# The output stage's refilling fetch, issued ahead of a group's stores instead of behind them

**Trace summary.** The page is one execution under the profiler, slowest core; times in us unless marked ns, Lnnn a source line. Parts: engine busy times, 40 slices in busy tenths (PEclk is TensorE's granted clock), DMA queues, the critical chain, the costliest instruction groups (busy, mean ns, idle before and its releaser), DMA issues.

```text
span 1862.2 us, 65784 instructions
## 1 busy us (share of the span) xinstructions
PE 1686.2 (91%) x28528; PEld 850.1 (46%) x28528; DVE 1635.9 (88%) x2762; ACT 1201.0 (64%) x1221; POOL 813.0 (44%) x533
## 2 busy tenths in 40 slices
PE   5999999999999999999999999999999999666530
PEld 2555555555555555555555555555555554000000
DVE  5799999999999999999999999999999988999860
ACT  3566666666666666666666666666666664999860
POOL 3555555555555555555555555555555552000000
PEclk9999999999999999999999999999999999555555
DMA  8355555445544444455555544445444416999999
GB/s 177 93 139 138 138 138 134 118 133 133 138 131 133 131 132 129 137 138 138 138 138 137 136 124 130 130 136 146 93 93 93 93 26 228 344 423 423 423 422 380
DMA packets 99317, 316.72 MB, mean 170 GB/s; under 512 B 11072, under 2 KB 44224, under 8 KB 85760
## 3 DMA queue, kind: packets, MB, share of 16 engines
q1 hardware_dynamic: 99072, 312.88, 55.4%
HBM read 190.68 MB, written 122.16 MB: 168 GB/s over the span
## 4 chain that ended last, share of the span: by engine, by line
PE 82%; ACT 8%; DMA 4%; issue 1%; DVE 1%; POOL 0%; SPq 0%; POOLq 0%; DVEq 0%
PE conv L497 79%; ACT conv L707 5%; PE conv L509 3%; DMA X<-x_dram 2%; DMA out_dram<-X 2%; ACT X L715 1%; DMA XA<-in_x 0%; DVE X L1051 0%; POOL X L747 0%; ACT Y L715 0%; DVE wst L975 0%; PE conv L539 0%; ACT Tc L715 0%; ACT XL L715 0%; ACT F L715 0%
## 5 line engine op out<-in xcount | busy, mean ns | idle before, releaser
L497 PE MATMUL conv<-XH,wst 64*64 64x496 f16 (+3 forms) x18432 | 1034.6, 373 | 2.6 <-DVE wst L975 2.6
L497 PEld LDWEIGHTS conv<-XH,wst 64*64 64x64 f16 x18432 | 541.7, 107 | 474.0 <-issue 53.6
L747 POOL TENSOR_TENSOR X<-X,H 128x1024 f32<-128x1024 f32 x127 | 357.6, 2816 | 657.1 <-DVE H L897 657.1
L497 PE MATMUL conv<-XL,wst 64*64 64x496 f16 (+3 forms) x9216 | 534.2, 373 | 0.6 <-issue 0.4
L497 PEld LDWEIGHTS conv<-XL,wst 64*64 64x64 f16 x9216 | 274.0, 107 | 216.9 <-issue 3.3
L641 ACT ACTIVATE S<-conv,both 128x1024 f32<-128x1024 f32 x127 | 153.0, 1204 | 291.5 <-PE conv L497 290.7
L624 ACT ACTIVATE F<-conv,both 128x1024 f32<-128x1024 f32 x128 | 154.2, 1205 | 261.9 <-PE conv L497 261.9
L918 DVE SCALAR_TENSOR_TENSOR Y<-MB,Y 128x1024 f32<-128x1024 f16 x124 | 278.8, 2285 | 0.0
L738 POOL TENSOR_TENSOR XL<-XN,XH 128x1024 f16<-128x1024 f32 x128 | 270.7, 2137 | 6.9 <-ACT XH L616 6.9
L587 PE MATMUL conv<-MA,wst 32*128 32x512 f16 x256 | 129.6, 608 | 93.3 <-DVE X L1051 56.8
L892 DVE TENSOR_TENSOR Tc<-Tc,S 128x1024 f32<-128x1024 f32 x127 | 155.6, 1225 | 56.5 <-ACT Tc L642 56.0
(11 more groups left out here) (143 smaller groups left out, 1112.3 us busy)
## 6 DMA issues: line engine op xcount, KB each, us to landing
X<-in_x SPq DMA_DIRECT2D x128, 512.0 KB, 6.4
x_dram<-X SPq DMA_DIRECT2D x52, 1024.0 KB, 5.9
out_dram<-X SPq DMA_DIRECT2D x72, 512.0 KB, 16.2
XA<-in_x SPq DMA_DIRECT2D x128, 256.0 KB, 7.3
MB<-mask_dram SPq DMA_DIRECT2D x124, 256.0 KB, 4.0
X<-x_dram SPq DMA_DIRECT2D x24, 1024.0 KB, 17.3
Y<-x_dram SPq DMA_DIRECT2D x4, 1024.0 KB, 12.1
out_dram<-Y SPq DMA_DIRECT2D x8, 512.0 KB, 17.2
```

The lines of the kernel that those rows point to most:

```text
L497: last = mm(to, wst[rows_of(from_half), TAPS * wpart + tap, outs], source, start=(n == 0), stop=(n == len(PASSES) - 1))
L747: nc.gpsimd.tensor_tensor(at, at, pixels(H, h), ALU.add).then_inc(s["x1_ready"], 1)
```

**Timings so far.**

- Median of three runs: 1864.09 us
- Time of the profiled execution: 1864.01 us
- Its span in the profile: 1862.2 us
- TensorE busy: 1686.2 us (91%)
- VectorE busy: 1635.9 us (88%)
- ScalarE busy: 1201.0 us (64%)
- Read from HBM, written to HBM: 190.68 MB, 122.16 MB
- Issue to landing, x1 fetched into X, median: 17.3 us
- Issue to landing, a store out of X, median: 16.2 us
- SyncE's wait at line 455 for stores out of X, from 1550 us on: 49.4 us, 24 times
- Last work of a compute engine: a ScalarE ACTIVATE of 1.15 us that starts at 1814.01 us

**Computes.**

```python
# layer 0: group norm, 3x3 convolution to three gates, a recurrence over 64 steps
x = x + _L0_conv_ref(_gn(x), L0_conv_conv_w, L0_conv_conv_b, L0_conv_h0)
# layer 1: group norm, then a batch norm whose statistics run over all images
x = x + _L1_conv_ref(_gn(x))

# inside _L1_conv_ref, y = _gn(x); inv needs the sums over every image
m = y.sum(axis=1) != 0
inv = 1.0 / jnp.sqrt(var + EPS)
out = jnp.where(m[:, None, :, :], y * inv[None, :, None, None], y)
```

**Modification.**

`FETCH_LAG` goes from 3 to 2, and within a turn of the loop the fetch stands ahead of the stores. Before, the turn for group p issues its stores and then fetches into the buffer of group p - 3. Now it fetches into the buffer of group p - 2 and then issues the stores of group p. The first fetch thus comes ahead of the third group's stores instead of behind the fourth group's. The number of transfers, their sizes and every other engine's program are the same.

```diff
-FETCH_LAG = 3
+FETCH_LAG = 2
...
             for p in range(GROUPS):
-                put(p)
                 if 0 <= p - FETCH_LAG < GROUPS - KEPT:
                     fetch_x1(p - FETCH_LAG + KEPT)
+                put(p)
```

**Effect.** New time over old: 1.0185, so slower.

The changed kernel takes 1897.72 us (median of 4 runs, 1896.25 to 1902.39), beside 1863.39 us for the kernel before in the same comparison. The ratio is 1.0185, 95% interval 1.0173 to 1.0197: slower by 34 us, 1.8%. The forecast was 1861.5 us with a range up to 1868 us, so it missed on the slower side.

What follows compares the result with a forecast made beforehand. The prediction took the output stage to be bound by its DMA engines, fully busy at 424 GB/s from 1620 us. Its sum was 1864.1 - 2.6 (ramp) = 1861.5 us, range 1858.5 to 1868 us.

Steps and rivals of the forecast that it cites:

- The gain at the ramp: Output stage, 1597 to 1612 us: the earlier first refilling fetch brings back two thirds of 3.9 us, about 2.6 us.
- the depth: Output stage's 41 rounds: 2 MB queued, 5 us, outlast 3.4 us fixed costs; perhaps 0.2 us dry in a few.
- The rival of the prediction: Output stage: landing plus issue over 5 us, engines idle 0.25 us in 41 rounds, 1872 us; slower given 0.18.
- The last stretch: End of output stage: 20 stores follow each other without a fetch in either kernel, as before; no term in the sum.

Runs made afterwards that it cites:

- a control with 64 partitions and the same places in the output: Changed kernel, still two 64-partition stores per group, but each group goes to a contiguous 1 MB of the output, as with wide stores; 1894.69 us, ratio 1.0152.

**Why the prediction was wrong.**

The prediction named the limit rightly: the output stage is bound by DMA, and the bytes are the same. It forecast 1861.5 us; the kernel took 1897.72 us, 34 us more than the kernel before.

**The gain at the ramp** was put at 2.6 us, for a fetch issued about 6 us earlier. It was issued 5.3 us earlier (1596.18 instead of 1601.49 us), and the rate between 1597 and 1612 us rose from 314 to 338 GB/s, which is 0.9 us. The sign was right, the size was a third. The fetches that follow are held back by their own waits: from the fourth on each goes out later than before (1614.15 against 1612.01 us). And the ramp was taken as a time of engines not yet full, while the DMA share there was already 0.96 over those 15 us. The stores of 64 partitions were slow in themselves: their 4 KB packets between 1589.5 and 1601 us took 231 ns on average, in the full turns 159 ns.

**The step that failed was the depth.** The prediction held 2 MB of transfers behind the awaited store, 5 us at 424 GB/s, against fixed costs of 3.4 us, taken from a 1 MB store of the main stage that lands in 5.9 us, and saw 1.5 us to spare. That count lets 16 DMA engines finish as one. They do not. A stop put into the kernel before (after the last fetch SyncE waits until all that it issued has landed, and then goes on) showed them running out over about 5 us: their busy share fell 0.75, 0.74, 0.44, 0.33, 0.12 in successive microseconds. The changed kernel's own trace has the spread too: between 1640 and 1760 us the first and the last of the 16 landings of a fetch are 3.2 to 4.8 us apart, 4.0 us in the median. A store has landed only when its slowest engine is done, and by then the fastest are about 4 us further, nearly all of the 5 us that 2 MB gives them. The main cause of the measured outcome is this: 2 MB behind each awaited store do not keep the engines fed. The turns ran at 367 instead of 423 GB/s, 24 us of the 38 us between the two profiled spans. That it is the depth is shown: with half a megabyte more (the fetch issued between a group's two stores) the turns were back at 422 GB/s and the kernel took 1872.59 us, and with 4 MB (lag 3, fetch still ahead of the stores) it took 1864.27 us, no different from the kernel before.

By the Trainium skill, DMA: Bandwidth & Descriptors, section "Why a DMA increments its semaphore by 16 and not by 1", the up to 16 engines of a transfer finish independently, and only the full count says that all data has landed. The stop agrees: SyncE went on at 1813.38 us, just after the last of the 16 landings at 1813.32 us, and 5 us after the first at 1808.39 us.

That the spread uses up the depth fits three traces. With 2.5 MB, 6.2 us of work, the landings of a fetch are 3.1 to 3.6 us apart and the turns are full. With 2 MB and stores of all 128 partitions they are 1.2 to 2.1 us apart until 1640 us, and the rate from 1620 us on is 423 GB/s; from 1644 us on they are 2.7 us and more apart, and the rate falls to 365. By these figures, as an estimate, 2.6 us of work beyond the spread were enough and 2.3 us no longer; the changed kernel has 1.0 us. Which comes first, the wider spread or the first late turn, the traces do not tell.

**Why no idle time shows.** The rival of the prediction spoke of idle engines, and the DMA share fell only from 1.02 to 1.00. The time lies inside packets of the fetches. Of the 2683 packets of 8 KB that start between 1640 and 1760 us, 378 take over 450 ns, in the kernel before 2 of 3099, and 309 ns is the median in both. The excess is 195 us over 16 engines, 12 of the 16 us that this stretch loses. With 2.5 MB there are 6 such packets.

**The prediction's own rival had the right mechanism and too small a size.** It let the engines run out of work in each turn, because a landing and the issue behind it take over 5 us, and allowed 0.25 us a turn, 10 us in all, and 1872 us. From 1642 to 1824 us the turns took 5.69 us on average (182.11 us for 32 turns), 0.74 us more than 4.95.

**The last stretch was taken as equal in both kernels, and was not.** Twenty groups' stores follow one another with no fetch and no wait for a landing, yet ran at 340 instead of 418 GB/s, 11.5 us. Each store takes 64 of the 128 partitions, and that width is part of the cause: stores of 128 partitions in the changed schedule ended at 420 GB/s, a control with 64 partitions and the same places in the output at 346. The loss needs no short queue in the turns before: the stop alone, in the schedule of the kernel before, brought 338 GB/s and 1880.08 us, and the run with 2.5 MB had full turns and still 340 at the end.

Two things go with a last stretch at 338 to 346 GB/s, and the runs do not part them. The first is that the engines are close together. When all started at once after the stop, the rate was 197 and 188 GB/s and most packets of 4 KB took 320 ns instead of 159, twice as long. In the stretches at 338 to 346 GB/s such packets take 190 to 194 ns on average, in those of 64 partitions at 418 and 419 GB/s 159 to 160, and the 32 landings of a group's two stores lie 2.7 to 3.4 us apart, at 418 and 419 GB/s 6.3 to 6.4 us. It fits that such stores reach the full rate only while some engines are at the lower half and others at the upper; which engine is where, no row shows. The second is the backlog. SyncE issued the last 24 stores of 64 partitions in 34.45 us in the kernel before, 365 GB/s, slower than the engines took them at 418. There a store out of X landed 10.0 us after its issue in the median, in the stretches at 338 to 346 GB/s 5.5 to 5.7 us: only the kernels that enter the stretch with a long queue (4 or 6 MB behind each awaited store) can go faster than SyncE issues such stores. Stores of 128 partitions were issued faster, the last 24 in 31.67 us in the changed schedule, 397 GB/s, and stood in a queue that took 13.6 us from issue to landing. So how much of the 11.5 us belongs to the engines being in step and how much to the spent backlog stays open.

The Trainium skill, SBUF — State Buffer, section "Door 1: The DMA port swizzle", says that partitions 0 to 63 reach only 8 of SBUF's 16 DMA ports, and gives 196 GB/s at 1 MiB. The 197 and 188 GB/s after the stop agree. It is no limit for such stores queued one behind another: the last stretch of the kernel before, the same stores of the two halves in turn, held 418 GB/s, over twice that rate.

The first theory after the result, that the width explains everything, fell: with wide stores the changed schedule still took 1884.31 us, and its turns stayed at 365 GB/s.

**What to carry to other kernels.**

Before a wait on a landing is moved closer to its transfer, count what stands in the queue behind the awaited transfer, and hold it against the fixed costs plus the spread of the DMA engines, not against a median landing time alone; here 2 MB were too little, 2.5 MB enough for the rate in the turns, and 4 MB left nothing to gain. A DMA share of 1 with the rate under its usual level is the mark of both losses, since the share did not fall as the rate did; the packets' durations tell them apart (long packets of fetches in the turns, of stores in the last stretch). Where a stretch of back-to-back stores is issued more slowly than the engines can take them, what is queued when it begins counts, so a stop or a short queue ahead of it can cost long after it is over. Here the last stretch lost 11.5 us to that and to engines in step with stores of 64 partitions, and nothing with stores of 128.

**What the runs showed of the hardware.**

The step is sharp. From 2 to 2.5 MB behind the awaited store the rate of mixed fetches and stores went from 367 to 422 GB/s, with the time from a fetch's issue to its landing nearly the same (8.8 and 8.6 us; 12.4 us with 4 MB, 17.3 us with 6).

The lower rate lasts. After one stop the engines worked through some 50 us of 64-partition stores at 338 GB/s and did not come apart again, and with stores of 128 partitions and 2 MB the turns held 423 GB/s from 1620 to 1640 us; once lost, full rate did not return while fetches were issued.

A lack of queued work does not always show as idle time. With fetches among the transfers the share stayed at 1.00 and 378 packets of 8 KB took over 450 ns in place of 309. With stores of 128 partitions alone, in the ramp of the old schedule (1593 to 1603 us), the share was 0.79, and no packet of 4 KB took over 200 ns.
